# Slots of the expert stage two apart instead of one, with plans moved or split

## The diff under test

The transpose of a slot, its first product and its second now lie two slots apart each instead of one. The weight copies, score banks and hidden tiles rotate over three buffers instead of two, the rows loaded and the results over twelve instead of eight. Experts' numbers are still read eight at a time. The first plan moves behind the second layer norm's statistics in VectorE's order; the second plan is made in four pieces ahead of slots 33 to 36 instead of in one. The second part's pad rows are stored one by one between the loads of slots 39 to 46 instead of all ahead of them.

```diff
@@ -53,10 +53,12 @@
 CAP = BATCH * T
 REGION = CAP + 256
 PICKS = 2 * BATCH * T
-RING = 8
+RING = 12
+REGS = 8
 XRING = 4
-LAG_UP = 1
-LAG_DOWN = 2
+LAG_UP = 2
+LAG_DOWN = 4
+DEEP = 3
 
 
 SPARE = EXPERTS - 1
@@ -71,6 +73,7 @@
 SENDS = (range(0), range(0, 3), range(3, 6), range(6, 8))
 KQ = 4
 PER = 3
+PLAN_AT = PER * (GROUP * (DRAINED - TAIL) - 1)
 ADD_FROM = SLOTS_A + 11
@@ -253,10 +256,10 @@
 
         xg = sb("xg", [128, RING, ROW])
         xt = sb("xt", [128, XRING, 128])
-        w1c = sb("w1c", [128, 2, HID])
+        w1c = sb("w1c", [128, DEEP, HID])
         yo = sb("yo", [128, RING, D])
 
-        hid = probT[:, :, 0:HCH, :]
+        hid = probT[:, :, :, :].rearrange("p r (a c) t -> p (r a) c t", c=HCH)
         def pairs(ap):
             return ap.rearrange("p (g b k d) -> p g b k d", b=GROUP, k=2, d=D)
@@ -269,7 +272,7 @@
 
         ps_ts = bank("ps_ts", 2 * 512)
         ps_st = bank("ps_st", 2 * 512)
-        ps_score = [ps_ts[:, 0:512], ps_ts[:, 512:1024]]
+        ps_score = [ps_ts[:, 0:512], ps_ts[:, 512:1024], ps_st[:, 512:1024]]
         ps_xT = bank("ps_xT")
         ps_proj = bank("ps_proj")
         ps_o = bank("ps_o")
@@ -458,12 +461,10 @@
                 sp.dma_start(rows[zeros:zeros + 128 * SPARE, :].rearrange("(i p) c -> p i c", p=128),
                              padrow[:, :].unsqueeze(1).broadcast_to([128, SPARE, ROW])).then_inc(s_pads, 16)
 
-            def pads(part):
-
-                sp.wait_ge(s_plan, PLAN * part + PAD_ROWS)
-                for e in range(EXPERTS):
-                    r = row_of(pad_row[0:1, part, e:e + 1], EXPERTS * REGION - 128)
-                    sp.dma_start(rows[bass.ds(r, 128), :], padrow[:, :]).then_inc(s_pads, 16)
+            def pad(part, e):
+
+                r = row_of(pad_row[0:1, part, e:e + 1], EXPERTS * REGION - 128)
+                sp.dma_start(rows[bass.ds(r, 128), :], padrow[:, :]).then_inc(s_pads, 16)
 
             def scattered(part):
@@ -483,13 +484,16 @@
             def gather(G):
                 sp.dma_start(yb[G], picked_v[:, GROUP * G:GROUP * (G + 1), :, :]).then_inc(s_yb[G], 16)
 
-            pads(0)
+            sp.wait_ge(s_plan, PAD_ROWS)
+            for e in range(EXPERTS):
+                pad(0, e)
             scattered(0)
-            for j in range(SLOTS_A - RING):
+            for j in range(SLOTS_A - EXPERTS):
                 load(j)
-            pads(1)
-            for j in range(SLOTS_A - RING, SLOTS_A):
-                load(j)
+            sp.wait_ge(s_plan, PLAN + PAD_ROWS)
+            for e in range(EXPERTS):
+                load(SLOTS_A - EXPERTS + e)
+                pad(1, e)
             scattered(1)
             for j in range(SLOTS_A, SLOTS_A + RING):
                 load(j)
@@ -706,8 +710,8 @@
                 j = slot_of(n, LAG_UP)
                 if j is not None:
                     act.wait_ge(f_up, j + 1)
-                    wait(act, f_down, j - 1)
-                    nc.scalar.activation(hid[:, j % 2, :, :], heads(ps_score[j % 2][:, :]),
+                    wait(act, f_down, j - DEEP + 1)
+                    nc.scalar.activation(hid[:, j % DEEP, :, :], heads(ps_score[j % DEEP][:, :]),
                                          ACT.Gelu).then_inc(f_gelu, 1)
                 G, late = divmod(n - ADD_FROM - 3, 2)
                 if G in PARTS[0] and not late:
@@ -900,40 +904,51 @@
...
+                def counted():
...
+                def spread():
...
+                def passed():
...
+                def placed_slots():
...
+                return counted, spread, passed, placed_slots
...
+            second_plan = []
@@ -983,11 +998,6 @@
                 if k == 0 and G is not None:
                     label(G)
                     position(G)
-                if (g, k) == (TAIL - 1, 1):
-                    plan(0)
-                    nc.vector.memset(before[:, :], 0.0).then_inc(s_reset, 1)
-                if (g, k) == (DRAINED - 1, 3):
-                    plan(1)
                 G = group(g, LAG_OUT)
                 if k == 3 and G is not None:
                     dve.wait_ge(s_rs2, G + 1)
@@ -1015,6 +1025,15 @@
                 if k == 2 and G is not None:
                     parts[:] = routing(G)
                     parts[0]()
+                if (g, k) == (TAIL - 1, 1):
+                    counted, spread, passed, placed_slots = plan(0)
+                    counted()
+                    spread()
+                    passed()
+                    placed_slots()
+                    nc.vector.memset(before[:, :], 0.0).then_inc(s_reset, 1)
+                if (g, k) == (DRAINED - 1, 3):
+                    second_plan[:] = plan(1)
                 if isinstance(g, int) and (g, k) == (0, 1):
                     early_setup()
                 if isinstance(g, int) and (g, k) == (1, 0):
@@ -1025,14 +1044,16 @@
             turn = {}
 
             def slot(n):
+                if 0 <= n - PLAN_AT < 4:
+                    second_plan[n - PLAN_AT]()
                 j = slot_of(n, 0)
                 if j is not None:
-                    if j % RING == 0:
-                        turn["experts"] = experts_of(mybir.EngineType.DVE, j, min(RING, SLOTS - j))
-                    wait(dve, f_up, j - 1)
+                    if j % REGS == 0:
+                        turn["experts"] = experts_of(mybir.EngineType.DVE, j, min(REGS, SLOTS - j))
+                    wait(dve, f_up, j - DEEP + 1)
                     nc.vector.tensor_copy(
-                        w1c[:, j % 2, :],
-                        w1s[:, turn["experts"][j % RING], :].rearrange("p o h -> p (o h)")).then_inc(f_w1, 1)
+                        w1c[:, j % DEEP, :],
+                        w1s[:, turn["experts"][j % REGS], :].rearrange("p o h -> p (o h)")).then_inc(f_w1, 1)
                 j = slot_of(n, LAG_DOWN)
                 if j is not None:
                     r = j % RING
@@ -1219,14 +1240,14 @@
             turn = {}
 
             def slot(n):
-                if n % RING == 0:
+                if n % REGS == 0:
 
                     first = max(n - LAG_DOWN, 0)
-                    if first + RING + LAG_UP > SLOTS_A:
+                    if first + REGS > SLOTS_A:
                         pe.wait_ge(s_plan, 2 * PLAN)
                     turn["first"] = first
                     turn["experts"] = experts_of(mybir.EngineType.PE, first,
-                                                 min(n + RING - LAG_DOWN, SLOTS) - first)
+                                                 min(n + REGS - LAG_DOWN, SLOTS) - first)
 
                 j = slot_of(n, 0)
                 if j is not None:
@@ -1240,11 +1261,11 @@
 
                     pe.wait_ge(f_xt, j + 1)
                     pe.wait_ge(f_w1, j + 1)
-                    wait(pe, f_gelu, j - 1)
+                    wait(pe, f_gelu, j - DEEP + 1)
                     for c in range(HCH):
                         last = nc.tensor.matmul(
-                            ps_score[j % 2][:, c * 128:(c + 1) * 128],
-                            w1c[:, j % 2, c * 128:(c + 1) * 128],
+                            ps_score[j % DEEP][:, c * 128:(c + 1) * 128],
+                            w1c[:, j % DEEP, c * 128:(c + 1) * 128],
                             xt[:, j % XRING, :], start=True, stop=True)
                     last.then_inc(f_up, 1)
                 j = slot_of(n, LAG_DOWN)
@@ -1253,7 +1274,7 @@
                     pe.wait_ge(f_gelu, j + 1)
                     wait(pe, f_y, j - 1)
                     for c in range(HCH):
-                        last = nc.tensor.matmul(ps_y[j % 2][:, 0:D], hid[:, j % 2, c, :],
+                        last = nc.tensor.matmul(ps_y[j % 2][:, 0:D], hid[:, j % DEEP, c, :],
                                                 w2s[:, e, c, :].rearrange("p o d -> p (o d)"),
                                                 start=(c == 0), stop=(c == HCH - 1))
                     last.then_inc(f_down, 1)
```

More of the change, by code:

```diff
@@ L901, in then @@
                     dve.wait_ge(s_plan, PLAN * part + at[0])
[L903 to L933, removed]
@@ L934, in plan @@
-                assert at[0] == PLAN
+                def counted():
+                    dve.wait_ge(s_total, part + 1)
+                    then(nc.vector.tensor_copy(total[:, :], total_at[:, 0:EXPERTS]))
+                    then(nc.vector.tensor_tensor(prow[:, :], total[:, :], regions[:, part, :], ALU.add))
+                    then(nc.vector.tensor_copy(pad_row[:, part, :], prow[:, :]))
+                    then(nc.vector.tensor_scalar(srow[:, 0:BATCH], iota[:, 0:BATCH], 128.0, None, ALU.mult))
@@ new lines, in spread @@
+                def spread():
+                    then(nc.vector.tensor_tensor(
+                        more[:, :, :], total[:, :].unsqueeze(2).broadcast_to([128, EXPERTS, BATCH]),
+                        srow[:, 0:BATCH].unsqueeze(1).broadcast_to([128, EXPERTS, BATCH]), ALU.is_gt))
```

(23 more changed lines are left out.)

## What the kernel has to compute

```python
x = x + jnp.tanh(g_xattn[0]) * xattn(ctx_2048, _layernorm(x), mask, mask, ...)   # 32 x 128 rows, 8 heads
x = x + jnp.tanh(g_ffn[0]) * ffn(_layernorm(x), router_w, w1, w2)

# ffn: 8 experts, width 128, hidden 512, two experts for a row
probs = jax.nn.softmax(xf @ router_w.T, axis=-1)
topv, topi = jax.lax.top_k(probs, 2)
topv = topv / (topv.sum(axis=-1, keepdims=True) + 1e-09)
cw = (jax.nn.one_hot(topi, e, dtype=xf.dtype) * topv[..., None]).sum(axis=1)
h = jax.nn.gelu(jnp.einsum('td,edh->teh', xf, w1), approximate=False)
y = jnp.einsum('teh,ehd->ted', h, w2)
out = jnp.einsum('te,ted->td', cw, y)
```

## Where the time went without the edit

| | |
|---|---|
| time of the kernel, median of 3 (lowest to highest) | 447.37 us (446.19 to 448.81) |
| the profiled execution: its time, its span | 448.54 us, 446.7 us |
| TensorE busy | 369.7 us (83%) |
| GpSimd busy | 268.4 us (60%) |
| VectorE busy | 227.2 us (51%) |
| ScalarE busy | 183.3 us (41%) |
| granted TensorE clock, mean | 0.938 of full speed |
| chain of waits: TensorE, issue, VectorE, GpSimd, DMA | 67%, 14%, 6%, 4%, 4% |

### One profiled run, no edit

How to read it: one execution, slowest core, us unless ns; L and a number is a source line. 1 busy time by engine, 2 the same in 40 slices (tenths; PEclk the granted TensorE clock), 3 DMA queues, 4 the chain that set the end, 5 groups by cost and what they waited for, 6 DMA issues and landing times.

```text
span 446.7 us, 9992 instructions
## 1 busy us (share of the span) xinstructions
PE 369.7 (83%) x3067; PEld 304.4 (68%) x3067; DVE 227.2 (51%) x884; ACT 183.3 (41%) x428; POOL 268.4 (60%) x355
## 2 busy tenths in 40 slices
PE   0699999998999999999547878769766999999960
PEld 0566666676666667676336768769766999999960
DVE  1435345667778687777571534324225333365323
ACT  2164544554554555544323524423222444444420
POOL 2446354642787878868350785775855665677560
PEclk9899999998999999999855999989968999999995
DMA  7213330202122111760112121221212223743306
GB/s 212 64 38 116 117 112 26 71 25 61 32 71 63 44 47 44 194 133 25 51 54 54 56 61 55 72 61 52 75 51 81 66 69 105 238 116 111 82 13 212
DMA packets 44323, 36.04 MB, mean 81 GB/s; under 512 B 5426, under 2 KB 40151, under 8 KB 44272
## 3 DMA queue, kind: packets, MB, share of 16 engines
q1 hardware_dynamic: 35504, 24.83, 20.2%
q0 software_dynamic: 4544, 8.47, 5.7%
q10 hardware_dynamic: 4224, 2.10, 1.7%
HBM read 22.82 MB, written 13.47 MB: 81 GB/s over the span
## 4 chain that ended last, share of the span: by engine, by line
PE 67%; issue 14%; DVE 6%; POOL 4%; DMA 4%; SPq 1%; another core or an unknown queue 1%; ACT 1%; DVEq 0%; POOLq 0%
PE ps_ts L1245 17%; PE ps_proj L1256 8%; PE ps_o L1256 8%; PE ps_st L1085 5%; PE ps_st L1088 5%; PE ps_o L1176 3%; PE ps_proj L1132 3%; PE ps_proj L1136 2%; PE ps_ts L1102 2%; DVE x2n L998 2%; PE ps_tail L1163 2%; PE ps_ts L1106 2%; PE ps_tail L1154 2%; DMA maskn<-mask 2%; DVE tw L848 1%
## 5 line engine op out<-in xcount | busy, mean ns | idle before, releaser
L1245 PE MATMUL ps_ts<-xt,w1c 128*128 128x128 f32 x624 | 87.7, 286 | 10.4 <-issue 8.2
L1245 PEld LDWEIGHTS ps_ts<-xt,w1c 128*128 128x128 f32 x624 | 79.8, 200 | 12.1 <-issue 9.2
L598 POOL DMA_INDIRECT picked<-yo,xg x78 | 79.0, 1013 | 13.1 <-POOL pscratch L588 8.5
L710 ACT ACTIVATE probT<-ps_ts 128x512 f32<-128x512 f32 x78 | 46.5, 597 | 66.2 <-PE ps_ts L1245 43.4
L565 POOL DMA_INDIRECT rows<-xr,posi x64 | 63.3, 989 | 16.1 <-issue 15.8
L539 POOL TENSOR_TENSOR kblk<-kT,headcol 128x512 fp32r<-128x512 f32 x32 | 33.3, 1040 | 52.5 <-ACT kT L645 52.3
L588 POOL TENSOR_TENSOR pscratch<-minus_half 1x1 f32<-1x1 f32 x102 | 26.9, 264 | 54.1 <-DVE yo L1041 49.9
L946 DVE TENSOR_REDUCE rowmax<-ps_ts 128x8 fp32r<-128x1024 f32 x32 | 39.1, 1221 | 36.5 <-PE ps_ts L1106 36.5
L1088 PEld LDWEIGHTS ps_st<-negident,rowmax 128*128 128x128 f32 x256 | 30.9, 189 | 24.3 <-issue 24.3
L632 ACT ACTIVATE probT<-ps_st,pencol 128x1024 f32<-128x1024 f32 x32 | 35.6, 1113 | 27.7 <-PE ps_st L1088 27.0
L1256 PE MATMUL ps_o<-w2s,probT 128*128 x312 | 43.2, 283 | 4.3 <-issue 4.3
(11 more groups left out here) (141 smaller groups left out, 626.1 us busy)
## 6 DMA issues: line engine op xcount, KB each, us to landing
xg<-rows SPq DMA_DIRECT2D x78, 65.0 KB
ctxs<-ctxT SPq DMA_DIRECT2D x32, 128.0 KB, 2.1
xs<-x SPq DMA_DIRECT2D x8, 256.0 KB
w1s<-w SPq DMA_DIRECT2D x4, 512.0 KB, 3.6
w2s<-w SPq DMA_DIRECT2D x8, 256.0 KB
maskbc<-picked SPq DMA_DIRECT2D x4, 512.0 KB
out<-xs ACTq DMA_DIRECT2D x8, 256.0 KB
maskbc<-mask SPq DMA_DIRECT2D x6, 256.0 KB
```

Of the source, the lines that this page charges most:

```text
L598: nc.gpsimd.indirect_dma_start(out=picked, out_offset=bass.IndirectOffsetOnAxis(ap=xg[:, r, D + 1:D + 2].bitcast(I32), axis=0), in_=yo[:, ...
L710: nc.scalar.activation(hid[:, j % 2, :, :], heads(ps_score[j % 2][:, :]), ACT.Gelu).then_inc(f_gelu, 1)
L1245: last = nc.tensor.matmul(ps_score[j % 2][:, c * 128:(c + 1) * 128], w1c[:, j % 2, c * 128:(c + 1) * 128], xt[:, j % XRING, :], start=True ...
```

## A guess before measuring

TensorE was taken to bound undisturbed expert slots, so gains had to come from their start and the mixed steps: 3 + 4 + 4 + 2 = 13 us off 447.4, about 435 us, range 427 to 443.

## Timing with the edit

The kernel now needs 3.7% less time.

| | before | after |
|---|---|---|
| time, median of 4 each, taken together (lowest to highest) | 446.78 us (445.14 to 448.81) | 430.12 us (429.77 to 431.2) |
| ratio, with its 95% interval | | 0.9629 (0.9584 to 0.9674) |
| the profiled execution: its time, its span | 448.54 us, 446.7 us | 431.2 us, 429.4 us |
| mean granted TensorE clock | 0.938 | 0.950 |

The change takes 16.7 us off. The page of the kernel after: its span, the busy times and the chain of waits.

A forecast was written before the change was run, and what follows sets the result against it.

The forecast's parts named there:

- Slots that run alone: Undisturbed expert slots late in the run: TensorE already busy 19.50 of 20 us, so next to nothing to win.
- Start of the slots: Before the first expert slot: layer norm statistics ahead of the first plan end GpSimd's wait about 5 us earlier; gain 3 us.
- Second plan: VectorE's one-piece plan, beside which TensorE idles 3.85 us: split over four slots it fits in the slack; gain 4 us.
- the stall ahead of it: TensorE's 4.30 us stall at 327 us, begun by ScalarE waiting off the core: two slots of slack hide perhaps 2 us.
- Mixed steps: Steps mixing routing and expert slots: short VectorE and ScalarE waits shrink; 4 counted of about 14 us of TensorE idle time.
- The end: Last sends, gathers and adds: unchanged, the two extra slots of drain carrying no extra matmuls.
- The way to the other side: Later sends and held loads leave TensorE waiting at slots 39 to 50, some 8 us; kernel 452 us; slower given 0.06.

## Afterwards

### Why the forecast held its direction and range, and what it mis-sized

The forecast was 435 us, in a range of 427 to 443, from 447.4; measured were 430.12 us against 446.78. **The main cause is the deeper pipeline together with the row buffers that it needs.** With depth and twelve rows alone, plans and pads as before, the kernel took 437.39 us (ratio 0.9756, interval 0.9682 to 0.983), about 10 of the 17 us. The two belong together: the changed kernel with eight rows took 448.36 us (ratio 1.0027), with TensorE waiting 17.8 us for row loads, and the kernel before with twelve rows 448.21 us (0.9973). The rest comes of the plans and pads, but only on top of the depth: alone they brought 446.70 us (0.9989). The deeper pipeline works in two places. While the slots run alone it removes a regular gap of TensorE, 4.6 us in all; in the mixed steps TensorE waits less: from slot 0 to 38 it was idle for 24.2 us before, 22.4 with the plans and pads alone, 18.2 with depth and rows alone, and 16.9 in the changed kernel. Lags, three buffers and twelve rows were not parted from each other further than this.

Step by step, by the profiled executions:

- **Slots that run alone, expected: next to nothing. This is the step that failed.** I took 19.50 busy of 20 us for a full engine. The missing 0.5 us was one of a row of regular gaps of 0.7 to 1.0 us, one at every eighth slot, where the experts' numbers are read into registers. From slot 38 to 77 the stretch went from 78.6 to 74.0 us, with TensorE busy all the time, so the gain was 4.6 us. That the reads made the gap is shown by the kernel before with four reads at a time instead of eight: 75.4 us for the same stretch and 444.31 us in all (0.9917). The gap was to be seen in the trace before: slots 40 to 48 take 15.9 us there, and eight slots at 1.89 us take 15.1.
- **Start of the slots, expected 3 us.** The wait of GpSimd ended 6.3 us sooner and the first load went out 4.8 us sooner, but slot 0 began only 1.9 us sooner, held by VectorE's routing chain and TensorE's transposes behind it, which had not moved (234.87 us before, 235.34 after). The order of waits was right, the size a little high if slot 0 is the measure. Slot 3 is a better one: in the deep kernel it moved from 242.9 to 240.2 us between the old and the new places of plans and pads, and the first plan's place with the pads was worth 4.6 us there (437.39 to 432.75 us; the two were not parted).
- **Second plan, expected 4 us, and the stall ahead of it, 2 us.** From slot 31 to 38 the time fell from 28.5 to 22.0 us, 6.5 us against 6. That the two agree is in part luck: the same stretch took 20.7 us in one execution of the kernel before with four reads at a time, whose stall fell elsewhere. The share of the split is smaller than I gave it: in one piece the kernel took 432.75 us, 2.6 us more, with overlapping intervals. The deeper pipeline already took a part: beside the unsplit plan of 4.9 us TensorE idled 3.85 and 4.53 us with one slot of slack, 2.59 and 2.05 us with two, and beside the first two pieces not at all.
- **Mixed steps, expected 4 us.** From slot 0 to 31 the time fell by 8.1 us, of which 2.7 is work put off to the end, so 5.4 us. This too is one execution of each. The two stretches together are firmer: 14.6 us less, 11.9 without the work put off, against the 4 + 4 + 2 = 10 us forecast for the mixed steps, the second plan and the stall.
- **The end, expected unchanged.** It grew by 3.8 us: the 2.7 us put off, and about 1.1 us more. The last second products now follow each other at 0.90 us, while GpSimd issues a send each 1.35 us:

```profile
411.53 1.06 PE L1277 MATMUL ps_proj<-w2s,probT 128*128 x8
...
412.43 1.06 PE L1277 MATMUL ps_o<-w2s,probT 128*128 x8
412.52 1.00 POOL L602 DMA_INDIRECT picked<-yo,xg  x1 [0.15 <-POOL pscratch L592]
...
413.87 1.00 POOL L602 DMA_INDIRECT picked<-yo,xg  x1 [0.16 <-POOL pscratch L592]
...
415.23 1.00 POOL L602 DMA_INDIRECT picked<-yo,xg  x1 [0.16 <-issue]
418.00 0.38 SPq L485 DMA_DIRECT2D kblk<-picked  x1
```

  The last product starts at 412.43 and the last send at 415.23, 2.8 us later; before, 430.93 and 433.22, 2.3 us. That is half of the 1.1 us; the other half lies in the last gathers and adds, which the change leaves as they were.

The sum of the terms by these cuts, 1.9 + 5.4 + 6.5 + 4.6 - 1.1 = 17.3 us, is the difference of the two spans; the forecast had 13. The pure slots, put at nothing, are the size of the shortfall; the misses of the other terms (1.9 for 3, 5.4 for 4, 6.5 for 6, -1.1 for 0) cancel, and that is luck. The way to the other side, rows late after a longer lag, is a real one: it is what the changed kernel does with eight rows, where the pure slots took 87.2 us. A row's buffer must be sent and loaded again between its second product and its slot's turn: six slots in the kernel before, four with the longer lag and eight rows, eight with twelve. The changed kernel shows no wait for a load.

What stays open: VectorE and ScalarE stop several times in the mixed steps for something outside the engines, in every kernel here (5.38 us on ScalarE and 6.30 us on VectorE before, 5.85 us on VectorE after). In the changed kernel ScalarE (3.71 us until 316.61) stopped with VectorE (until 316.57), and TensorE paused meanwhile between matmuls of one product (0.77 and 1.03 us). No run touched it, and the change did not remove it. Nor was it measured how far TensorE's sequencer runs ahead of its matmuls, so why eight reads stop them and four do not is not shown.

### What to carry to other kernels

A longer lag between stages must come with buffers for the whole way of the data, up to the last transfer that frees them: here 4 of 12 rows were the difference between 430 and 448 us. Look for what a stretch at 97% does once a period before calling it full. And an early start is worth something only where the stages behind it have slack to keep it: the same moves of plans and pads brought nothing with one slot of slack and 4.6 us or more with two.

### What the runs showed of the hardware

- Reading eight values into registers made TensorE's next transpose 0.66 to 1.04 us late in a stretch where a second product started 1.1 us after its GELU had ended (366.27 and 367.37 us), and not at all where it started 3.0 us after (347.20 and 350.19 us); four values at a time did not delay it either. The Trainium skill, in "TensorE: Matmul & The Clock Gate", section "Architectural detail: the array is 16× 32×32, not 1× 128×128", gives TensorE's queue a depth of 64 instructions. That fits an engine which is fed from a store while its sequencer reads registers; no run here shows how full the queue was.
- GpSimd's indirect sends take 1.35 us each from one to the next (412.52, 413.87, 415.23), against 1.90 us for a slot: enough while slots run, too slow for the last three.
- The stops of VectorE and ScalarE for something outside the engines last several us (one on ScalarE 6.66 us), and TensorE's matmuls after one run at the lower clock: after 4.30 us of idle time eight took 2.07 us instead of 1.06 us, at a granted clock of 0.50 (1.2 GHz). The Trainium skill, in "Runtime: NRT & Kernel Launch", section "Instruction fetch mechanics", says that an engine's sequencer fetches its instructions in blocks over its own DMA queue, which is mostly hidden, and that a taken branch out of what it holds makes it stall. In the windows of two stops in the changed kernel (281 to 289 and 311 to 320 us) the DMA view lists no packet of the instruction queues, in those of two stops in the kernel with depth and rows alone (283 to 293 and 323 to 331 us) it lists one each; so the traces do not settle whether it is that.
